# Message parts read as upper halves of fp32 values, and the gate product one step later

### Which function is being tuned?

```
gate = silu(edge_attr @ W1.T + b1) @ W2.T + b2
ei = emb[atom_z[src]]
ej = emb[atom_z[dst]]
adapt_logit = sum(ei * (ej @ adaptW.T), axis=-1)
gate = gate + adapt_logit
cw = where(distances < 6, 0.5 * (cos(pi * distances / 6) + 1), 0)
msg = gate * h[dst] * (cw * mj)[:, None]        # mj = node_mult[dst]
agg = segment_sum(msg, src)
agg = agg / clip(segment_sum(mj, src), 1e-8)
x = x + layernorm(h + agg) * gamma + beta       # h = relu(layernorm(x))
# then, on h = relu(layernorm(x)): five steps of
m = segment_sum(w[:, None] * h[row], col)       # w from the in-degrees
h = 0.2 * m + 0.8 * x
```

### Which lines change?

In the tile stage the message is no longer converted to bf16 by ScalarE. The three fp32 values (message, first rest, second rest) are kept in one tile, `left`, and the matmuls and subtractions read the upper 16 bits of each as a bf16 value (`upper`), every second half-word. Both subtractions follow the message directly on VectorE. The buffer of the rows' one-hots moves to the `hot` tile, and VectorE waits ahead of the message for the aggregation of two tiles before. In the rounds, the copy of the slots and the gate product on VectorE, and GpSimd's first two stores that wait for them, go from step 2 to step 3 of the same round.

```diff
-            cells = [3 * 8 * ROW, 8 * H, 8 * 3 * H, 12 * P]
+            cells = [3 * 8 * ROW, 2 * 8 * 3 * H]
...
-            msg = spare[:, ends[0]:ends[1]].rearrange("p (c h) -> p c h", c=8)
-            msg3 = spare[:, ends[1]:ends[2]].bitcast(BF).rearrange("p (n c k h) -> p n c k h", n=2, c=8, k=3)
-            hot_src = spare[:, ends[2]:ends[3]].bitcast(BF).rearrange("p (n c e k) -> p n c e k", n=3, c=4, k=2)
+            left = spare[:, ends[0]:ends[1]].rearrange("p (n c k h) -> p n c k h", n=2, c=8, k=3)
+            upper = spare[:, ends[0]:ends[1]].bitcast(BF).rearrange("p (n c k h x) -> p n c k h x", n=2, c=8, k=3, x=2)[:, :, :, :, :, 1]
+            hot_src = hot[:].rearrange("p a e k -> p (a e k)").bitcast(BF)[:, 0:3 * 4 * P * 2].rearrange("p (n c e k) -> p n c e k", n=3, c=4, k=2)
...
# GpSimd, rounds
-                    if k == 2 and inside(i, 0):
+                    if k == 3 and inside(i, 0):
                         pool.wait_ge(f_m1, i + 1)
...
# ScalarE, tiles
-                        if 0 <= i < TILES:
-                            act.wait_ge(g_msg, i + 1)
-                            if i >= 2:
-                                act.wait_ge(g_agg, i - 1)
-                            nc.scalar.activation(msg3[:, i % 2, :, 0, :], msg, ACT.Copy).then_inc(g_hi, 1)
-                    if k == 2 and 0 <= i < TILES:
-                        act.wait_ge(g_r, i + 1)
-                        nc.scalar.activation(msg3[:, i % 2, :, 1, :], msg, ACT.Copy).then_inc(g_mid, 1)
...
# TensorE, tiles
-                                last = nc.tensor.matmul(ps_agg, hot_src[:, (i - 1) % 3, n // 3 // 2, :, n // 3 % 2], msg3[:, (i - 1) % 2, n // 3, n % 3, :],
+                                last = nc.tensor.matmul(ps_agg, hot_src[:, (i - 1) % 3, n // 3 // 2, :, n // 3 % 2], upper[:, (i - 1) % 2, n // 3, n % 3, :],
...
# VectorE, rounds: was inside "if k == 2", after hot_dst
-                        if inside(i, 0):
+                    if k == 3 and inside(i, 0):
                             dve.wait_ge(f_gate, i + 1)
                             if inside(i, 3):
                                 dve.wait_ge(f_move, i + 4)
...
                             V.tensor_copy(sidx[:, b].rearrange("p (s m) -> p s m", s=2), pos_f[:, b]).then_inc(f_pos, 1)
                             V.tensor_tensor(outrow[:, b, :, 0:H], ps_gate, early[:, b, :, 0:H], ALU.mult).then_inc(f_m1, 1)
...
# VectorE, tiles
-                        if 1 <= i:
-                            dve.wait_ge(g_mid, i)
-                            V.tensor_tensor(msg3[:, (i - 1) % 2, :, 2, :], msg, msg3[:, (i - 1) % 2, :, 1, :], ALU.subtract).then_inc(g_lo, 1)
...
-                        if i:
-                            dve.wait_ge(g_lo, i)
+                        if i >= 2:
+                            dve.wait_ge(g_agg, i - 1)
+                        msg, rest, last = (left[:, i % 2, :, c, :] for c in range(3))
                         V.tensor_tensor(msg, rows[:, r, :, H:2 * H], logit[:].to_broadcast([P, 8, H]), ALU.mult).then_inc(g_lh, 1)
                         dve.wait_ge(g_lh, i + 1)
                         V.tensor_tensor(msg, msg, rows[:, r, :, 0:H], ALU.add).then_inc(g_msg, 1)
-                    if k == 2 and 0 <= i < TILES:
-                        dve.wait_ge(g_hi, i + 1)
-                        V.tensor_tensor(msg, msg, msg3[:, i % 2, :, 0, :], ALU.subtract).then_inc(g_r, 1)
+                        dve.wait_ge(g_msg, i + 1)
+                        V.tensor_tensor(rest, msg, upper[:, i % 2, :, 0, :], ALU.subtract).then_inc(g_r, 1)
+                        dve.wait_ge(g_r, i + 1)
+                        V.tensor_tensor(last, rest, upper[:, i % 2, :, 1, :], ALU.subtract).then_inc(g_lo, 1)
```

More of the change, by code:

```diff
@@ L173, in gnn_kernel @@
         g_in = [sem(f"g_in{k}") for k in range(3)]
-        g_low, g_hot, g_tr, g_trc, g_ei, g_prod, g_log, g_lh, g_msg, g_hi, g_r, g_mid, g_lo, g_agg, g_out = (
-            sem("g_" + n) for n in ("low", "hot", "tr", "trc", "ei", "prod", "log", "lh", "msg", "hi", "r", "mid", "lo", "agg", "out"))
+        g_low, g_hot, g_tr, g_trc, g_ei, g_prod, g_log, g_lh, g_msg, g_r, g_lo, g_agg, g_out = (
+            sem("g_" + n) for n in ("low", "hot", "tr", "trc", "ei", "prod", "log", "lh", "msg", "r", "lo", "agg", "out"))
         count = [0]
@@ L1094, in point @@
                             V.tensor_scalar(hot_dst[:], ps_across, pidx_f[:], None, ALU.is_equal).then_inc(f_hott, 1)
-                        if inside(i, 0):
[L1096 to L1105, removed]
+                    if k == 3 and inside(i, 0):
+                        dve.wait_ge(f_gate, i + 1)
+                        if inside(i, 3):
+                            dve.wait_ge(f_move, i + 4)
+                        dve.wait_ge(f_hmc, i + 1)
+                        if not (isinstance(i, int) and i < 2):
+                            for s in range(2):
+                                dve.wait_ge(f_put[s], i * 32 - 32)
+                        dve.wait_ge(f_posf, i + 1)
+                        V.tensor_copy(sidx[:, b].rearrange("p (s m) -> p s m", s=2), pos_f[:, b]).then_inc(f_pos, 1)
+                        V.tensor_tensor(outrow[:, b, :, 0:H], ps_gate, early[:, b, :, 0:H], ALU.mult).then_inc(f_m1, 1)
                     if k == 3 and inside(i, 3):
```

### Where does the old version spend its time?

One profiled execution on the slowest core, in us unless ns is written; L12 is line 12 of the kernel. 1 busy time (PEld: TensorE's weight loads), 2 busy tenths in 40 slices (PEclk: granted clock), 3 DMA queues, 4 the chain that ended last, 5 costly groups with the idle time before them and its releaser, 6 DMA issues. The chain is left out here.

```text
span 2717.1 us, 80432 instructions
## 1 busy us (share of the span) xinstructions
PE 2079.2 (77%) x31661; PEld 1732.0 (64%) x31661; DVE 1554.3 (57%) x3056; ACT 749.0 (28%) x1753; POOL 1118.2 (41%) x921
## 2 busy tenths in 40 slices
PE   2202898989898989989898997666652499999997
PEld 2200666667666666666666766555542499999997
DVE  4628866666666666666666774766767622222222
ACT  0204333333333333333333333444442000000000
POOL 3760477676767676767676774000000000000000
PEclk9999865565656565656555655555555699999998
DMA  8951121121212121212111122222221599999996
GB/s 253 346 139 24 36 61 57 52 60 50 63 44 67 42 71 37 74 33 76 37 59 53 56 63 89 74 97 97 67 95 41 202 365 342 348 366 347 375 345 229
DMA packets 149121, 361.97 MB, mean 133 GB/s; under 512 B 68521, under 2 KB 76553, under 8 KB 148601
## 3 DMA queue, kind: packets, MB, share of 16 engines
q1 hardware_dynamic: 119072, 312.84, 32.8%
q0 software_dynamic: 29776, 45.27, 6.2%
HBM read 255.83 MB, written 102.19 MB: 132 GB/s over the span
## 5 line engine op out<-in xcount | busy, mean ns | idle before, releaser
L796 POOL DMA_INDIRECT by_tile<-outrow,sidx x404 | 515.4, 1276 | 267.0 <-issue 125.1
L1461 PE MATMUL ps_u<-u_hl,ring 128*128 128x96 f16 (+1 forms) x12005 | 538.9, 208 | 84.0 <-DVE u_hl L1514 69.8
L1461 PEld LDWEIGHTS ps_u<-u_hl,ring 128*128 128x128 fp8e4 x12005 | 538.0, 98 | 84.7 <-issue 84.7
L845 ACT ACTIVATE full<-counts 128x392 fp8e4<-128x392 f32 x800 | 354.2, 494 | 762.0 <-PE counts L913 753.8
L800 POOL DMA_INDIRECT ag<-in_attr,kept x404 | 475.8, 1178 | 214.0 <-issue 102.6
L913 PEld LDWEIGHTS counts<-hot_tile,hot_low 64*128 64x128 f16 x6400 | 277.5, 113 | 323.6 <-issue 179.0
L913 PE MATMUL counts<-hot_tile,hot_low 64*128 64x49 f16 x6400 | 322.4, 210 | 209.5 <-DVE hot_mult L1065 170.7
L919 PE MATMUL ps_tot<-hot_mult,hot_low 128*128 128x98 f16 x3200 | 282.7, 269 | 8.7 <-issue 8.7
L919 PEld LDWEIGHTS ps_tot<-hot_mult,hot_low 128*128 128x128 f16 x3200 | 240.3, 133 | 22.0 <-issue 9.8
L1062 DVE TENSOR_TENSOR hot_low<-cols,e_low 128x2048 f16<-128x2048 f16 x200 | 243.7, 1218 | 0.0
L1073 DVE TENSOR_TENSOR hot<-cols,place 128x4096 f16<-128x4096 f16 x101 | 230.6, 2283 | 0.0
(11 more groups left out here) (267 smaller groups left out, 2414.4 us busy)
## 6 DMA issues: line engine op xcount, KB each, us to landing
ring<-counts_d SPq DMA_DIRECT2D x245, 784.0 KB, 5.9
counts_d<-full SPq DMA_DIRECT2D x50, 784.0 KB
by_tile<-zrows SPq DMA_DIRECT2D x14, 1848.0 KB, 19.9
win<-by_tile SPq DMA_DIRECT2D x98, 264.0 KB, 2.9
ag<-in_attr,kept POOLq DMA_INDIRECT x404
by_tile<-outrow,sidx POOLq DMA_INDIRECT x404
dwin<-by_dst SPq DMA_DIRECT2D x101, 60.0 KB
by_dst<-drow SPq DMA_DIRECT2D x1, 2940.0 KB, 21.0
```

The source lines that it names most:

```text
L796: pool.indirect_dma_start(by_tile[c // 2][:, :], bass.IndirectOffsetOnAxis(ap=sidx[:, b, c:c + 1], axis=0), outrow[:, b, c, :], None).then ...
L845: last = nc.scalar.activation(full[:, slot, h, :, w0:w0 + 8], counts[:, i, 0:8 * TILES].rearrange("p (w t) -> p t w", w=8), ACT.Copy, scal ...
L1461: last = nc.tensor.matmul(ps_u[k][:, j - j0, 0:wide], ring[:, j, t * P:(t + 1) * P], u_hl[:, it % 2, t, 0:wide], start=(t == 0), stop=(t = ...
```

### How fast was the old version?

| | us |
|---|---|
| time, median of 3 (2722.06 to 2724.52) | 2724.23 |
| the profiled execution's own time | 2718.84 |
| its span | 2717.1 |
| TensorE matmul busy | 2079.2 |
| VectorE busy | 1554.3 |
| ScalarE busy | 749.0 |
| GpSimd busy | 1118.2 |

### What did the forecast say?

It took TensorE, fed by VectorE, as nearly always busy in the rounds and VectorE as pacing the tile stage. From 2724 us it took 35 us (rounds) and 50 us (tile stage), giving 2639 us, range 2590 to 2690.

### What happened to the run time?

Run time went down by 3.4%.

The changed kernel takes 2629.61 us (2625.75 to 2632.85, 4 runs), the kernel before 2723.14 us beside it: ratio 0.9658, 95% interval 0.9638 to 0.9678, 93.5 us less. The profiled execution spans 2624.9 us against 2717.1 us.

What follows compares the result with a forecast made beforehand.

Steps and rivals of the forecast that it cites:

- two terms: Rounds: 35 us credited from TensorE's wait for one-hots; tile stage: 50 us credited from VectorE's wait for ScalarE's copies.
- VectorE's 1.95 us of wait per tile for ScalarE's copies are the cost, 96 us in all: Tile stage: VectorE idles 1.95 us per tile before the two subtractions, 96 us of wait at stake over 49 tiles.
- Half of it comes back, 50 us: Tile stage: half of the 96 us credited, 50 us; then the path from one-hots back to VectorE limits it.
- 0.4 of TensorE's 83.2 us of wait, 35 us: Rounds: next one-hots built before the wait for moves in two rounds of five; 35 of 83.2 us credited.
- Stores into the sorted table start later, but GpSimd has slack: Rounds: transfers into the sorted table start later, but GpSimd has slack; no time was charged for it.
- Every second half-word costs nothing: Tile stage: such reads should cost TensorE nothing; 49 such columns took 215 ns, 48 packed ones 210 ns.
- The later product holds bank_a and the rows longer and everything ends slower: Rounds: bank_a and output rows held about 1.3 us longer in 101 rounds, 130 us added, 2769 us; chance slower 0.06.

### Why was the prediction right, and where it was off?

The main cause of the gain: in the tile stage VectorE, which sets the pace there, no longer waits for ScalarE to convert the message. 98.6 us of such waits went, and the stage became 60.8 us shorter. In the rounds TensorE is busy nine tenths of the time; it now waits 64.8 us less for VectorE's one-hots, and the rounds became 35.6 us shorter. The prediction, 2639 us (2590 to 2690), was 85 us of gain from two terms; 93.5 us were measured (2629.61 us).

- *In the tile stage VectorE's 1.95 us of wait per tile for ScalarE's copies are the cost, 96 us in all.* Right, and the main cause of the outcome. The waits came to 98.6 us in the profile, 51 of them of 1.9 us on average, though a copy takes 0.52 us. The tile part alone took 62.1 us off (2657.7 us against 2719.8 us). With the tile part and ScalarE still making both copies, which nothing reads, the kernel took 2657.4 us, so it was the wait and not ScalarE's load. With the copies gone but the subtractions at their old steps it took 2665.7 us, so about 8 of the 62 us come from finishing the message earlier, a difference that the intervals do not separate from none.
- *Half of it comes back, 50 us, since the way from one-hots through transposes, ScalarE's copies and the logit matmuls then limits VectorE.* This is the term that was mis-sized, and its reason was wrong: 60.8 us of the tile stage went, 0.62 of the 98.6 us. In the changed kernel VectorE waited 0.6 us for the logit matmuls. It waited 23.7 us for an aggregation that still read the oldest of three one-hot buffers, and 19.6 us for loads of rows. With a fourth buffer added to the tile part alone, the wait for the aggregation vanished, 8.8 us came up before the product with the logit matmuls, and the tile stage of the profile fell from 320.4 to 304.3 us, though the measured times do not separate that kernel from the one with three (0.9746 and 0.9765 of before, intervals overlapping).
- *In the rounds a turn of one-hots moves ahead of VectorE's wait for the moves in two rounds of five, 0.4 of TensorE's 83.2 us of wait, 35 us.* The mechanism was right; the size was right by luck: with this part alone the kernel took 2687.1 us, 32.7 us less, and in the profile of the whole change the rounds are 35.6 us shorter. Two errors cancelled. The credit took the wait as spread evenly over the rounds, but 59.2 of 81.8 us stood before the two turns in question, and the whole change took 64.8 us off, four fifths instead of two. Then more than two fifths of that was given back. With the change made in the first round of a block only, one of the two turns lost its wait, the other kept 31.4 us, and the kernel took 20.7 us less.
- *Stores into the sorted table start later, but GpSimd has slack.* Wrong in part, and it hid the error above. By its busy time GpSimd is idle for a quarter of the rounds, but VectorE's wait for stores of two rounds before rose from 24.4 to 61.9 us and TensorE's for gathered attributes from 4.7 to 32.4 us. In the changed code GpSimd's gathers stand in the same step, right behind the two stores that wait for the gate product; before, these stores came a step earlier. TensorE's account fits: 64.8 us less wait for one-hots and 27.7 us more for attributes leave 37.1 us, beside rounds 35.6 us shorter. With the first round of a block alone it is 27.8 less 6.2, 21.6 us, beside 20.7 us of time. With the rounds part alone it closes less well: 63.7 less 21.1, 42.6 us, beside 32.7 us. That the later transfers are what gives time back is read from the traces, not shown by a run of its own.
- *Every second half-word costs nothing.* Right: 209 ns against 210 ns a matmul, 558 ns against 557 and 553 ns a subtraction.
- *The later product holds bank_a and the rows longer and everything ends slower.* This did not happen: the rounds part alone is faster. No wait of TensorE's moves for VectorE shows in either trace, and GpSimd's stores waited 32.7 us for the gate product where they had waited 41.7 us. The waits that did grow are the two of the point before.

How the rounds part works is seen in one round, the first of a block. VectorE before, in order of time (start and duration in us; idle time before it and what ended it in brackets):

```profile
1028.91 0.17 DVE L1104 CAST sidx<-pos_f 128x4 int32<-128x4 f32 x1 [3.58 <-PE bank_a L926]
1028.99 0.35 DVE L1105 TENSOR_TENSOR outrow<-bank_a,early 128x192 f32<-128x192 f32 x1
1029.26 0.56 DVE L1060 TENSOR_TENSOR hot_tile<-cols,e_tile 128x784 f16<-128x784 f16 x1
1029.73 1.22 DVE L1062 TENSOR_TENSOR hot_low<-cols,e_low 128x2048 f16<-128x2048 f16 x1
1030.87 1.04 DVE L1065 TENSOR_TENSOR hot_mult<-hot_tile,e_mult 128x784 f16<-128x784 f16 x2
```

TensorE before, the same round:

```profile
1027.20 1.47 PE L926 MATMUL bank_a<-facts,hot 128*128 x32
1028.60 1.94 PE L984 MATMUL bank_d<-attr_sb,w1s 40*48 40x512 f32 x2
1032.04 0.84 PE L913 MATMUL counts<-hot_tile,hot_low 64*128 64x49 f16 x16 [1.50 <-DVE hot_mult L1065]
```

VectorE idles 3.58 us for the moves (L926), then builds one-hots (L1060 to L1065) for 2.8 us, and TensorE idles 1.50 us for them. The changed kernel, VectorE in the same place:

```profile
1011.07 0.56 DVE L1052 TENSOR_TENSOR hot_tile<-cols,e_tile 128x784 f16<-128x784 f16 x1
1011.54 1.22 DVE L1054 TENSOR_TENSOR hot_low<-cols,e_low 128x2048 f16<-128x2048 f16 x1
1012.68 1.04 DVE L1057 TENSOR_TENSOR hot_mult<-hot_tile,e_mult 128x784 f16<-128x784 f16 x2
1014.73 0.17 DVE L1096 CAST sidx<-pos_f 128x4 int32<-128x4 f32 x1 [1.02 <-PE bank_a L918]
```

TensorE there:

```profile
1013.02 1.47 PE L918 MATMUL bank_a<-facts,hot 128*128 x32
1014.42 1.94 PE L976 MATMUL bank_d<-attr_sb,w1s 40*48 40x512 f32 x2
1016.30 0.85 PE L905 MATMUL counts<-hot_tile,hot_low 64*128 64x49 f16 x16
```

The one-hots are built while TensorE is still at the gate matmuls (L964, from 1011.15 us) and the moves. VectorE's wait shrinks to 1.02 us, and TensorE's counts follow with no gap.

### What carries over to other kernels?

When the pacing engine hands a value to another engine only to have it converted, count the wait and not the copy: two copies a tile, of 0.52 us each, held VectorE for 98.6 us over 49 tiles, and reading the upper half of the fp32 value in place removed them at no price on either reader. In an in-order queue, put independent work in front of a wait, not behind it; one such move, which puts a turn of one-hots ahead of the wait in two rounds of five, was worth 33 us. To size such a move, add up the waits at the very places that it changes, not a share of the total: here 59.2 of 81.8 us, not two fifths. Before crediting part of a wait, list every buffer that the freed engine will overwrite next: here a ring of three, not the path through the other engines, was the first to hold it.

### What did the runs show of the hardware?

- Reading bf16 at a step of two half-words has no visible price: 209 ns (48 columns) on TensorE as moving operand, 558 ns (384 elements) as second operand of an fp32 subtraction on VectorE.
- Extra work on ScalarE, which was busy for a third of the tile stage, cost nothing here: with 98 more copies (155.4 against 115.2 us busy) the kernel took 2657.4 against 2657.7 us.
- The granted clock of the tile stage, a mean over its two levels, was 0.64 with TensorE busy 218 of 322 us and 0.54 with it busy 226 of 383 us. In stretches of 20 us it lay between 0.50 and 0.59 before, and between 0.50 and 0.74 in the changed kernel. TensorE's busy time for the same work was 7.9 us shorter at 0.64. How much of the stage's gain the clock gives is not tested.
